# Gate product of a selective scan moved from GpSimd (fed by a ScalarE copy) to VectorE reading PSUM

### Which function is being tuned?

```python
def step(h, inp):                       # over 4096 tokens, 1024 channels, 16 states
    u_t, d_t, b_t, c_t = inp
    dA = jnp.exp(d_t[..., None] * A)
    dBu = (d_t * u_t)[..., None] * b_t[:, None, :]
    h = dA * h + dBu
    y = jnp.einsum('bdn,bn->bd', h, c_t)
    return (h, y)
...
y = y + u * D_skip
y = y * jax.nn.silu(z)                  # the gate product
out = y @ out_proj_w.T
...
probs = jax.nn.softmax(xf @ gate_w.T + gate_b, axis=-1)   # logits and their bias
```

### What was edited?

`gate` and `keep_logits` leave GpSimd's program and `copy_y` and `copy_lg` leave ScalarE's. VectorE now multiplies y in PSUM by z, once per channel tile, after the dBu product that follows the tile's second scan, and adds the bias to the logits in PSUM. `turn_back` now waits for the gate product of the tile before instead of for ScalarE's copy. The scan's four waits change their order. (The removals are cut here to their heads.)

```diff
-            def gate(q, b, c):                    # GpSimd
...
-                pool.tensor_tensor(yg[b][c], y_sb[c % 2][:, 0:TC], z_t[r], ALU.mult).then_inc(sem("B_gated"), 1)
...
-            def copy_y(q, b, c):                  # ScalarE
...
-                act.activation(y_sb[c % 2][:, 0:cols], y_lg_ps[:, 0:cols], ACT.Copy).then_inc(sem("B_y_moved"), 1)
...
             def turn_back(q, b, c):

                 n = NB * CI * q + CI * b + c
-                at_least(pe, sem("B_y_moved"), n)
+                at_least(pe, sem("B_gated"), n)
+                if c - 1 in LOGIT_C and not first_pair(q):
+                    pe.wait_ge(sem("B_logits_kept"), TT * (2 * (q - 1) + b) + LOGIT_C.index(c - 1) + 1)
                 pe.wait_ge(sem("B_yT_copied"), n + 1)
...
+            def gate(q, b, c):
+
+                n = NB * CI * q + CI * b + c
+                r = c % RING
+                if c == 0:
+                    at_least(dve, sem("B_out_done"), TT * (2 * q + b - 1))
+                if c == HC:
+                    at_least(dve, sem("B_out_done"), TT * (2 * q + b))
+                dve.wait_ge(sem(f"B_z_loaded{r}"), 16 * (q * (NB * CI // RING) + (CI * b + c) // RING + 1))
+                if c in LOGIT_C and not first_pair(q):
+                    dve.wait_ge(sem("B_logits_done"), TT * (2 * (q - 1) + b) + LOGIT_C.index(c) + 1)
+                dve.wait_ge(sem("B_y_ready"), n + 1)
+                dve.tensor_tensor(yg[b][c], y_ps, z_t[r], ALU.mult).then_inc(sem("B_gated"), 1)
+                if c in LOGIT_C and not first_pair(q):
+                    keep_logits(q - 1, b, LOGIT_C.index(c))
+
+            def keep_logits(q, b, a):
...
+                dve.tensor_tensor(logits[:, bass.ds(j0, NE)], lg_ps, gate_bb, ALU.add).then_inc(sem("B_logits_kept"), 1)
+
             def scan(q, b, c, h):
                 m = 2 * (NB * CI * q + CI * b + c) + h
                 at_least(dve, sem("B_summed"), m - 3)
+                dve.wait_ge(sem("B_started"), m + 1)
                 dve.wait_ge(sem("B_carried"), m + 1)
                 dve.wait_ge(sem("B_decays"), m + 1)
-                dve.wait_ge(sem("B_started"), m + 1)
...
                         elif not last:
                             inputs(*after(q, b), 0, 0)
+                        if h == 1 and c >= 2:
+                            gate(q, b, c - 2)
+                        elif h == 1 and not first:
+                            gate(*before(q, b), CI - 2 + c)
```

More of the change, by code:

```diff
@@ L190, in metaformer_layer @@
         yT = arena.take(TT * P)
-        y_sb = [arena.take(TC + NE) for _ in range(2)]
         yg_late = [arena.take(TC) for _ in range(HC)]
@@ L211, in metaformer_layer @@
         yT_ps, y_ps = bank[5], bank[6][:, 0:TC]
-        y_lg_ps = bank[6][:, 0:TC + NE]
         lg_ps = bank[6][:, TC:TC + NE]
@@ L623, in log_step @@
                     pool.tensor_tensor(o, o, sp_l, ALU.add).then_inc(sem("B_delta_made"), 1)
-            def gate(q, b, c):
[L627 to L634, removed]
-                pool.tensor_tensor(yg[b][c], y_sb[c % 2][:, 0:TC], z_t[r], ALU.mult).then_inc(sem("B_gated"), 1)
[L637 to L641, removed]
             def refine_rstd(q, b):
@@ L674, in group_b @@
                             log_step(*after(q, b), *LOG_AFTER[s])
[L675 to L681, removed]
             for k in range(LOG_STEPS):
@@ L694, in _ @@
                 group_b(STEPS - 1, b, False, b == 1)
[L695 to L698, removed]
             refine_rstd(STEPS - 1, 1)
[L700 to L704, removed]
             barrier(pool)
@@ L948, in copy_yT @@
                 act.activation(yT, yT_ps[:, 0:TT * P], ACT.Copy).then_inc(sem("B_yT_copied"), 1)
-            def copy_y(q, b, c):
[L952 to L960, removed]
-                act.activation(y_sb[c % 2][:, 0:cols], y_lg_ps[:, 0:cols], ACT.Copy).then_inc(sem("B_y_moved"), 1)
[L963 to L969, removed]
             def copy_x1(q, b, a, out_ps=misc_ps):
@@ L1037, in group_b @@
                             skip(q, b, c)
[L1038 to L1041, removed]
                         if not first:
@@ L1088, in _ @@
                 copy_yT(STEPS - 1, 1, c)
-                copy_y(STEPS - 1, 1, c)
             for a in range(TT):
@@ L1097, in _ @@
                 spread(STEPS - 1, 1, a, sp_q[:, a * DIM:(a + 1) * DIM])
-            copy_lg(0)
             token_rstd(STEPS - 1, 1)
             copy_tnT(STEPS - 1, 0, 1)
-            copy_lg(1)
             for a in range(TT):
@@ L1105, in _ @@
                 copy_tnT(STEPS - 1, 1, a)
-                copy_lg(TT + a)
             barrier(act)
@@ L1363, in _ @@
                     transpose_tn(STEPS - 1, b, a)
-                    at_least(pe, sem("B_lg_moved"), TT * b + a)
+                    at_least(pe, sem("B_logits_kept"), TT * (2 * (STEPS - 1) + b) + a)
                     logit(STEPS - 1, b, a)
@@ L1580, in inputs @@
                                   Brep[b][:, states, 1:TC], ALU.mult).then_inc(sem("B_started"), 1)
+            def gate(q, b, c):
[13 more added lines that the diff above has]
+            def keep_logits(q, b, a):
+                j0 = (q * TT + (b * (L // P) + a)) * NE
+                dve.wait_ge(sem("B_weights_loaded"), 48)
+                dve.wait_ge(sem("B_logits_done"), TT * (2 * q + b) + a + 1)
+                dve.tensor_tensor(logits[:, bass.ds(j0, NE)], lg_ps, gate_bb, ALU.add).then_inc(sem("B_logits_kept"), 1)
             def scan(q, b, c, h):
@@ L1611, in _ @@
                 group_b(STEPS - 1, b, False, b == 1)
+            for c in (CI - 2, CI - 1):
+                gate(STEPS - 1, 1, c)
+            for b in range(NB):
+                for a in range(TT):
+                    keep_logits(STEPS - 1, b, a)
             barrier(dve)
```

### What did one profiled run look like?

The page is one execution under the profiler, slowest core; times in us unless marked ns, Lnnn a source line. Parts: engine busy times, 40 slices in busy tenths (PEclk is TensorE's granted clock), DMA queues, the critical chain, the costliest instruction groups (busy, mean ns, idle before and its releaser), DMA issues.

```text
span 6652.9 us, 84042 instructions
## 1 busy us (share of the span) xinstructions
PE 5246.4 (79%) x27178; PEld 4256.9 (64%) x27178; DVE 4796.0 (72%) x3417; ACT 3986.1 (60%) x8794; POOL 3866.1 (58%) x2095
## 2 busy tenths in 40 slices
PE   7999966676766676776667676765399999999999
PEld 5777745555555555555555555553298898898888
DVE  6666649999999999999999999996823323332332
ACT  3444447888888888888888888884033333332332
POOL 1111129999999999999999999994111111111111
PEclk9999976677777777777777777776699999999999
DMA  2333342222322222222222222222012222221220
GB/s 94 102 102 98 100 107 55 66 75 68 73 65 75 65 76 67 76 67 76 67 72 70 73 70 70 71 65 75 3 22 78 68 47 54 71 76 25 72 72 7
DMA packets 385320, 454.82 MB, mean 68 GB/s; under 512 B 30387, under 2 KB 312115, under 8 KB 384530
## 3 DMA queue, kind: packets, MB, share of 16 engines
q1 hardware_dynamic: 364946, 414.84, 22.0%
q0 software_dynamic: 20096, 36.68, 3.0%
HBM read 332.12 MB, written 122.88 MB: 68 GB/s over the span
## 4 chain that ended last, share of the span: by engine, by line
DVE 49%; PE 40%; POOL 4%; issue 3%; ACT 2%; DVEq 1%; DMA 0%; SPq 0%; POOLq 0%; ACTq 0%
DVE buffer L1589 30%; DVE banks L1578 16%; PE banks L1437 4%; PE banks L1439 4%; PE banks L1438 4%; PE banks L1419 4%; PE banks L1421 4%; PE banks L1420 4%; PE banks L1187 3%; PE banks L1189 3%; PE banks L1188 3%; PE banks L1196 2%; POOL buffer L603 2%; ACT buffer L913 1%; POOL buffer L618 1%
## 5 line engine op out<-in xcount | busy, mean ns | idle before, releaser
L603 POOL TENSOR_TENSOR buffer<-buffer 128x2048 f32<-128x2048 f32 x512 | 2320.5, 4537 | 121.0 <-ACT buffer L905 118.7
L1589 DVE TENSOR_TENSOR_SCAN buffer<-buffer,banks 128x2048 f32<-128x2048 f32 x512 | 2263.4, 4421 | 68.0 <-DVE banks L1578 0.5
L1255 PE MATMUL banks<-buffer 128*128 128x128 f32 x8192 | 1525.4, 364 | 709.1 <-POOL buffer L603 707.8
L1255 PEld LDWEIGHTS banks<-buffer 128*128 128x128 f32 x8192 | 1381.5, 193 | 867.4 <-POOL buffer L603 834.5
L913 ACT ACTIVATE buffer<-buffer 128x255 f32<-128x255 f32 x4096 | 1680.8, 493 | 0.0
L1578 DVE TENSOR_TENSOR banks<-banks,buffer 128x2040 f32<-128x2040 f32 x512 | 1167.6, 2281 | 0.0
L759 POOL DMA_INDIRECT out_dram<-buffer x80 | 130.4, 1630 | 1578.2 <-DVE buffer L1841 1207.0
L1130 ACT ACTIVATE buffer<-banks,buffer 128x256 f32<-128x256 f32 (+1 forms) x640 | 296.1, 465 | 1193.6 <-PE banks L1421 1193.6
L1419 PE MATMUL banks<-buffer 128*128 128x256 f32 (+1 forms) x2560 | 712.8, 278 | 1.5 <-DVE buffer L1800 1.5
L1421 PE MATMUL banks<-buffer 128*128 128x256 f32 (+1 forms) x2560 | 712.4, 278 | 0.0
L1420 PE MATMUL banks<-buffer 128*128 128x256 f32 (+1 forms) x2560 | 711.8, 278 | 0.0
(11 more groups left out here) (210 smaller groups left out, 8889.7 us busy)
## 6 DMA issues: line engine op xcount, KB each, us to landing
buffer<-xdbl_d SPq DMA_DIRECT2D x256, 384.0 KB, 6.9
buffer<-in_w SPq DMA_DIRECT2D x64, 1024.0 KB, 7.5
z_d<-buffer SPq DMA_DIRECT2D x32, 1024.0 KB, 5.8
u_d<-buffer SPq DMA_DIRECT2D x32, 1024.0 KB, 5.8
buffer<-u_d SPq DMA_DIRECT2D x256, 128.0 KB, 2.2
buffer<-xdbl_d SPq DMA_DIRECT2D x128, 256.0 KB, 4.9
buffer<-z_d SPq DMA_DIRECT2D x256, 128.0 KB, 2.1
buffer<-in_x SPq DMA_DIRECT2D x32, 512.0 KB, 4.7
```

Source lines behind the costliest of these rows:

```text
L603: pool.tensor_tensor(hv, hv, Crep[b][:, h * HN:(h + 1) * HN, :], ALU.mult)\
L1255: ins = pe.matmul(yT_ps[:, a * P:(a + 1) * P], seg(hb[(2 * c + h) % 4])[:, k, a * P:(a + 1) * P], ident, start=False, stop=(h == 1 and k = ...
L1589: dve.tensor_tensor_scan(hb[(2 * c + h) % 4], dA[h], banks[:, 0:HN * TC], 0.0, ALU.mult, ALU.add)\
```

### How fast was the old version?

| | before |
|---|---|
| median of 3 runs | 6655.1 us (6653.71 to 6655.67) |
| the profiled execution | 6654.58 us, its span 6652.9 us |
| busy over the span | PE 79%, DVE 72%, ACT 60%, POOL 58% |
| chain that ended last | DVE 49%, PE 40%, POOL 4% |
| of it, DVE scan L1589 and dBu L1578 | 30% and 16% |
| 1400 to 4640 us (in B): busy | DVE 3111.85, POOL 3072.21, ACT 2668.99, PE 2204.00 of 3240 us |
| GpSimd gate product L635, in 2400 to 4600 us | x157, mean 735 ns |
| ScalarE copy of y L961, in 2400 to 4600 us | x156, mean 362 ns |

### What did the forecast say?

The prediction took VectorE to bound the scan stage. Products 64 us, bias additions 10, and TensorE's slip 10, less 8 for the waits and 2 for the tail, gave +74 us: 6729 us, range 6680 to 6775.

### Did it help?

The kernel now needs 2.3% more time.

The kernel after takes 6809.99 us (median of 4 runs, 6808.56 to 6810.57), the kernel before 6655.39 us in the same session: a ratio of 1.0232 with a 95% interval of 1.0215 to 1.025. The change makes the kernel 155 us slower. The profiled execution has a span of 6808.3 us, against 6652.9 us. One of the ten executions of the kernel with the new order of the waits alone took 6690.7 us at a granted clock of 0.802, where the other nine took 6610.0 to 6612.6 us at 0.848 or 0.849.

What follows compares the result with a forecast made beforehand.

Steps and rivals of the forecast that it cites:

- products and bias additions on VectorE: Scan stage, VectorE: 256 products at 0.25 us net each, 64 us, plus some 10 us for 64 bias additions.
- new order of the scan's waits: Gap before the other 256 scans: shorter by 0.10 us at most; 8 us taken off.
- TensorE held at `turn_back`: TensorE's sums slip about 2 us per pair; scans have slack, ScalarE's copies don't always; 10 us added.
- end of the stage and after: After the scans: the shorter tail gives back 2 us.
- the lowest case that the prediction named: Each pair of halves on VectorE: 0.11 us net for a product if it overlaps at both ends.
- Its way to end no slower: Gap before every scan shrinks to 0.03 us, product overlaps at both ends: 0.01 us more a pair, about 6658 us.
- The relief of ScalarE and GpSimd: Both engines end earlier in each half, so the copy and product they lose give nothing back.

### Why was the prediction wrong?

The prediction was 6729 us, in a range of 6680 to 6775 us; the kernel took 6810 us. The direction was right and the size was half of what came. Below, the scan stage goes over 512 halves of channel tiles, 16 to a group. `turn_back` is the step in which TensorE puts a tile's y back into PSUM bank 6, and `move_du` the ScalarE copy without which VectorE can't begin a tile. The measured difference of the two spans, 155.4 us, taken apart with the runs (the first three terms by the length from first to last scan: the kernel before 3590.2 us; products early and waits in their old order 3619.0 us; products early and waits in the new order 3595.2 us; the kernel after 3756.0 us):

| term | predicted | measured |
|---|---|---|
| products and bias additions on VectorE | +74 | +28.8 |
| new order of the scan's waits | -8 | -23.8 |
| TensorE held at `turn_back` | +10 | +160.8 |
| end of the stage and after | -2 | -8.4 |
| before the first scan | 0 | -2.0 |
| sum | +74 | +155.4 |

**The main cause.** The kernel is slower because TensorE's `turn_back` must wait for a gate product that VectorE makes late, behind the dBu product of the next tile. The dt product, which ScalarE needs for the decays of the next group, stands behind `turn_back` in TensorE's order. In the group measured it reached ScalarE 4.7 us later, everything behind it in ScalarE's order came late, `move_du` included, and VectorE stood still for that. This happens in two of every 16 halves and makes 160.8 us in all. Moving the products one half earlier in VectorE's order, with no instruction added or taken away, brought 6810 us down to 6650.7 us. Adding to the kernel before only a wait that holds `turn_back` at the same place, with no product moved, brought it from 6655 us up to 6812.1 us.

**The step that failed.** The prediction saw this coupling: it said that TensorE's sums slip by about 2 us in every pair of halves because `turn_back` waits for the product, and it put 10 us of time to that in all. The term came out at 160.8 us. Both figures came from one pair of halves, in which the sums behind `turn_back` stood 2.94 us for GpSimd anyway:

```profile
3022.26 3.30 PE L1255 MATMUL banks<-buffer 128*128 128x128 f32 x16 [2.94 <-POOL buffer L603]
```

So most of the delay of `turn_back` was hidden there. At a place where a dt product stands behind the sums, `turn_back` came 5.6 us later against the same scan, and the sums, which had stood only 0.88 us for GpSimd, hid little of it: the slip was 4.7 us. The chain from there, dt product, ScalarE's copy, exponential, decays, `move_du`, had 1.76 us of slack in the kernel before. The missing 3 us, measured in one group, came in 63 places in the whole kernel (the first and the ninth half of 32 groups, without the very first): 160.8 us, or 2.55 us each. The trace before hinted at it: in it ScalarE's copy of the dt product already waited 1.03 us for TensorE at such a place, so no slack lay between these two.

**VectorE's added work** was the term on which the prediction leaned: 0.25 us net for each of 256 products and 10 us for the bias additions. It was sized too large, 74 us against 28.8 us. The length of the product was right (0.42 us foreseen, 0.414 us measured), but it overlaps its neighbours at both ends (0.09 and 0.08 us) and fills the gap of 0.13 us. That is the lowest case that the prediction named, 0.11 us a pair, and it is what was measured with the bias additions in it; these took some 4.5 us. How the two VectorE terms share their sum of 5.0 us depends on the order in which they are counted: counted from the kernel with the new order of the waits alone (3546.6 us from first to last scan) the products early cost 48.6 us, 0.19 us a pair, since the gap in which they could hide is 0.035 us there.

**The order of the waits** is a gain hidden inside the slower kernel. With the products present the new order took 24.5 us less (6675.2 to 6650.7 us), and alone in the kernel before it took the time from 6654.7 to 6611.4 us. The prediction allowed 0.10 us at most for each of the 256 scans without a product in front, about what was found (0.13 to 0.04 us), but discounted it to 8 us. Its way to end no slower rested on a gap of 0.03 us between a scan and the next small instruction; that is the usual one in the trace, while the one place printed among the rows of the kernel before has 0.11 us (3107.29 + 4.42 to 3111.82).

**The relief of ScalarE and GpSimd** gave back nothing that shows during the scan, as predicted: with the products early the stage was 5.0 us longer than before (3595.2 against 3590.2 us), although both engines had less to do. Behind the last scan 8.4 us were gained against 2 us foreseen. All three kernels with the products on VectorE gained there, 7.0 to 8.4 us, and the kernel with only the added wait did not (2092.2 against 2090.9 us before); which step of the stage's end gave it was not separated.

### What carries over to other kernels?

When a read of a shared buffer moves to another engine, look first at where the new reader stands in that engine's order, and only then at what the read costs: here the place was worth 161 us and the work 29 us. For the engine that waits, follow what comes behind the wait in its own order to the next consumer, at every position of the repeating group and not at one, and subtract the slack there. When a change joins a gain and a loss, time its parts alone: the new order of the waits alone gives 6611 us, and is the fastest kernel of this study.

### What did the runs show of the hardware?

The order in which one instruction's waits are written was worth 0.09 us each time. With the wait for the dBu product just in front written last, the scan started 0.13 us after that product's end; with it written ahead of two waits that were already satisfied, 0.035 us after, in 452 of 512 halves. The Trainium skill, page "Perfetto Trace Analysis", section "Identifying Dependency Chains", says that further waits of an instruction may stand as semaphore instructions of their own in front of it. The trace agrees: its records, beyond the rows that the timeline prints, have such an instruction before nearly every scan. In 452 halves of the kernel before it holds the waits for the dBu product and the decays and starts 0.04 us after the product's end, takes 0.05 us, and the scan follows 0.04 us later. In the new order it holds the two satisfied waits and starts 2.2 us before the product's end, and the scan itself carries the wait for the product. In the other 60 halves the scan itself carries the wait for the sums, which is written first of all; the wait for the product then stays in the separate instruction, and the gap shrinks to 0.09 us only.

VectorE instructions that did not wait for the one in front overlapped it at their ends: the 128x256 product began 0.09 us before the dBu product ended, and the next scan 0.08 us before the product ended. So an instruction of 0.41 us put between a dBu product and its scan, whose gap had been 0.13 us, made the gap 0.24 us and added far less than its length.
